# Splitting a division wait, setting a sum aside, and moving a projection ahead of the weighted sums

## The diff under test

Four things are done. The wait for the division ahead of the weighted sums is split: pieces 0 to 2 wait for the last division of their own bank, and the fourth piece for the last division of all. The first sum row of an image goes to a tile of its own, `first_sum`, and is copied into `simg` one stage later, where the wait for the store now stands. On TensorE the projection comes ahead of the weighted sums. On ScalarE the eviction `high` comes between the exponents of the two head pairs of a stage, where it came after both.

```diff
--- before.py
+++ after.py
@@ -166,6 +166,7 @@
                             for k in (2, 3))
         rden = sb("rden", [128, 4, NH, 1])
         att_f = sb("att_f", [128, 4, NH, D])
+        first_sum = sb("first_sum", [128, C, 1])
         prep = att_f[:, :, :, :].rearrange("p a h d -> p (a h d)")
         ident_s, ident_h, ii_f = prep[:, 0:128], prep[:, 128:192].bitcast(F16), prep[:, 192:192 + TOK]
         norm_r = shared4[:, 2 * NPB * 256:3 * NPB * 256][:, 0:4 * C].rearrange("p (k c) -> p k c", k=4)
@@ -605,10 +606,11 @@
                             for t in (probs, probs_h):
                                 ins = s.activation(t[:, u % NPB, :], ps[:, EXP_BANK + u % 2, :], ACT.Exp, bias=shift[:, 0:1])
                             ins.then_inc(S["p_ready"], 1)
+                            if next_row and st < 3 and u % 2 == 0:
+                                high(row + 1, (n + 1) % 2, st)
                             if behind and u == 2:
                                 high_rows(row - 1, last_row)
                         if next_row and st < 3:
-                            high(row + 1, (n + 1) % 2, st)
                             if st == 1:
                                 masked_keys_high(row + 1, (n + 1) % 2)
                         if st == 3:
@@ -803,7 +805,7 @@
 
             def local_sum(n, m, q):
 
-                rows = simg[:, :, m * 4 + q + 2:m * 4 + q + 3]
+                rows = first_sum[:, :, :] if m == 0 and q == 0 else simg[:, :, m * 4 + q + 2:m * 4 + q + 3]
                 v.tensor_tensor(rows, local_parts[:, 0, :].unsqueeze(2), tl_r[:, :].unsqueeze(2), ALU.add)\
                     .then_inc(S["lc_own"], 1)
                 dve.wait_ge(S["lc_own"], n + 1)
@@ -856,8 +858,6 @@
                             low(row + 1, nr, st)
                         if n >= 2 or not start:
                             pair = b * NPAIR + (n - 2) * 4 + st
-                            if n == 2 and st == 0:
-                                dve.wait_ge(S["sum_st"], b * 16 + 16)
                             dve.wait_ge(S["lc_mm"], pair + 1)
                         if behind and st == 0:
                             normalise_fourth(row - 1, 1)
@@ -868,6 +868,10 @@
                                 group_spread(b + 1, group_cols)
                             if more and n == 5 and st == 1:
                                 group_var(b + 1, group_cols)
+                            if n == 2 and st == 1:
+                                dve.wait_ge(S["sum_st"], b * 16 + 16)
+                                dve.wait_ge(S["lc_ev"], pair)
+                                v.tensor_copy(simg[:, :, 2:3], first_sum[:, :, :])
                             local_sum(pair, (n - 2) % NWR, st)
                         if next_row and st == 0:
                             masked_queries(row + 1, nr)
@@ -1097,7 +1101,7 @@
                     pe.wait_ge(S["conv_lo"], it * 3 + 3)
                 if u % (HP // 2) == 0:
 
-                    pe.wait_ge(S["att_done"], it * 2 + 2 + u // (HP // 2))
+                    pe.wait_ge(S["att_done"], it * 2 + 1 + u // (HP // 2) + (3 in pieces))
                 pe.wait_ge(S["pl_ready"], it * HP + u + 1)
                 h0 = 2 * (u % (HP // 2))
                 for a in pieces:
@@ -1169,14 +1173,6 @@
                         products(r, us, rn, un)
                         for u in us:
                             subtracted(row, u)
-                        for pieces in ((0, 1, 2), (3,)):
-                            if pieces == (3,) and (n >= 2 or not start):
-                                pe.wait_ge(S["lc_ev"], b * NPAIR + (n - 2) * 4 + st)
-                            for u in us:
-                                if st:
-                                    weighted(row, r, u - 2, pieces)
-                                elif behind:
-                                    weighted(row - 1, 1 - r, HP - 2 + u, pieces)
                         if st < 3 and next_row:
                             if st == 0:
                                 pe.wait_ge(S["xl_done"], row + 2)
@@ -1188,6 +1184,14 @@
                             pe.wait_ge(S["conv_lo"], (row + 1) * 3 + (3 if next_row else 0))
                             mm3(staging, wpre_h[:, :], wpre_l[:, :], window_order(xh, n), window_order(xl, n))\
                                 .then_inc(S["pre_mm"], 1)
+                        for pieces in ((0, 1, 2), (3,)):
+                            if pieces == (3,) and (n >= 2 or not start):
+                                pe.wait_ge(S["lc_ev"], b * NPAIR + (n - 2) * 4 + st)
+                            for u in us:
+                                if st:
+                                    weighted(row, r, u - 2, pieces)
+                                elif behind:
+                                    weighted(row - 1, 1 - r, HP - 2 + u, pieces)
                         if more and n == 5 and st < 2:
                             pe.wait_ge(S["lc_ev"], b * NPAIR + (n - 2) * 4 + st)
                             (group_mean, group_variance)[st](b + 1, group_cols)
```

## What the kernel has to compute

```python
def block(x):                       # x: 8 x 128 x 64 x 64, f32
    h = group_norm(x)               # 32 groups
    local = bn(conv1x1(h, w_pre))
    local = concat(bn(conv3x3(local[:, :43], dilation=1)),
                   bn(conv3x3(local[:, 43:86], dilation=2)),
                   bn(conv3x3(local[:, 86:], dilation=3)))
    q, k, v = windows(conv1x1(h, w_qkv))     # 8x8 windows, 16 heads of 8
    p = softmax(q @ k.T * 8 ** -0.5 + bias)
    out = unwindow(p @ v)
    out = avgpool_8x1(out) + avgpool_1x8(out) + local
    out = bn(conv1x1(depthwise_8x8(out), w_pw))
    return x + out
y = block(x)
return y + conv3x3(group_norm(y), int4_weights(w1))
```

## Baseline

| | before |
|---|---|
| median of 3 runs | 2352.33 us (2351.31 to 2356.57) |
| profiled execution | 2347.61 us, span 2345.8 us |
| TensorE matmul busy | 2124.6 us (91%) |
| VectorE busy | 1578.8 us (67%) |
| ScalarE busy | 1382.1 us (59%) |
| GpSimd busy | 1054.3 us (45%) |
| exponents, L606, one pass of 128x512 | 687 ns mean, 1024 of them |

### One profiled run, no edit

How to read it: one execution, slowest core, us unless ns; L and a number is a source line. 1 busy time by engine, 2 the same in 40 slices (tenths; PEclk the granted TensorE clock), 3 DMA queues, 4 the chain that set the end, 5 groups by cost and what they waited for, 6 DMA issues and landing times.

```text
span 2345.8 us, 111743 instructions
## 1 busy us (share of the span) xinstructions
PE 2124.6 (91%) x49547; PEld 1625.0 (69%) x49547; DVE 1578.8 (67%) x3269; ACT 1382.1 (59%) x2305; POOL 1054.3 (45%) x941
## 2 busy tenths in 40 slices
PE   0599989998999999899989989998987999699999
PEld 0377777776777777777777767777777999244444
DVE  5667777776777777777777777776653443566674
ACT  0677777776777777678767777787742343011110
POOL 3255655564555555565556555555552334100000
PEclk9999999999999999999999999999999999799999
DMA  3100020002001000200010020001017999445441
GB/s 111 38 4 4 4 80 4 4 5 79 4 4 54 30 4 5 79 4 4 15 70 4 5 80 4 4 4 44 4 39 184 272 272 298 126 144 170 150 136 63
DMA packets 119592, 152.87 MB, mean 65 GB/s; under 512 B 6586, under 2 KB 106598, under 8 KB 114918
## 3 DMA queue, kind: packets, MB, share of 16 engines
q1 hardware_dynamic: 83424, 126.72, 17.4%
q10 hardware_dynamic: 35718, 19.51, 3.0%
HBM read 92.82 MB, written 50.77 MB: 61 GB/s over the span
## 4 chain that ended last, share of the span: by engine, by line
PE 52%; ACT 20%; DVE 12%; issue 8%; DMA 4%; POOL 1%; ACTq 0%; DVEq 0%; SPq 0%; POOLq 0%
PE ps L995 52%; ACT shared L606 9%; ACT v_h L570 4%; ACT kmh L575 4%; DVE v_l L766 4%; DMA sum_d<-simg 3%; DVE att_f L790 1%; DVE simg L807 1%; DVE simg L810 1%; ACT shared L588 1%; ACT kh L565 1%; DMA shared<-in_x 1%; DVE qm L772 1%; DVE rden L786 1%; DMA out_y<-shared 1%
## 5 line engine op out<-in xcount | busy, mean ns | idle before, releaser
L471 POOL TENSOR_TENSOR shared<-shared 128x512 f16<-128x512 f32 x512 | 593.0, 1160 | 734.9 <-ACT shared L606 734.8
L606 ACT ACTIVATE shared<-ps,shift 128x512 f32<-128x512 f32 (+1 forms) x1024 | 626.4, 687 | 379.8 <-PE ps L995 377.6
L995 PEld LDWEIGHTS ps<-wl,shared 128*128 128x128 f16 x9216 | 407.9, 101 | 55.4 <-issue 9.3
L995 PE MATMUL ps<-wl,shared 128*128 128x86 f16 (+1 forms) x9216 | 422.9, 206 | 9.5 <-DVE simg L810 6.1
L781 DVE TENSOR_REDUCE nmx<-ps 128x8 f16<-128x512 f32 x512 | 328.2, 682 | 24.3 <-PE ps L995 18.9
L995 PE MATMUL ps<-v_h,shared 128*128 128x36 f16 x4096 | 209.3, 179 | 91.2 <-DVE att_f L790 45.7
L484 POOL TENSOR_TENSOR shared<-shared,edge_s 128x512 f16<-128x512 f16 x256 | 267.1, 1065 | 0.0
L995 PE MATMUL ps<-shared,pool_s 128*128 128x256 f16 x2048 | 266.4, 273 | 0.0
L995 PE MATMUL ps<-shared,w1t 128*128 128x512 f16 x1152 | 259.5, 382 | 4.5 <-DVE shared L964 4.5
L995 PEld LDWEIGHTS ps<-qh,kmh 32*128 32x128 f16 x4096 | 179.5, 93 | 109.5 <-issue 109.5
L995 PEld LDWEIGHTS ps<-v_h,shared 128*128 128x128 f16 x4096 | 176.4, 96 | 113.4 <-DVE att_f L790 52.6
(11 more groups left out here) (150 smaller groups left out, 4294.3 us busy)
## 6 DMA issues: line engine op xcount, KB each, us to landing
x_s<-in_x SPq DMA_DIRECT2D x8, 2048.0 KB, 13.3
shared<-in_x SPq DMA_DIRECT2D x32, 512.0 KB, 3.8
out_y<-shared SPq DMA_DIRECT2D x32, 512.0 KB, 2.6
sum_d<-simg SPq DMA_DIRECT2D x7, 2304.0 KB, 8.9
shared<-sum_d SPq DMA_DIRECT2D x24, 504.0 KB, 4.2
dw_d<-v_h ACTq DMA_DIRECT2D x32, 256.0 KB, 7.3
dw_d<-v_l ACTq DMA_DIRECT2D x32, 256.0 KB, 7.1
shared<-dw_d SPq DMA_DIRECT2D x4, 2048.0 KB, 11.5
```

The source lines that it names most:

```text
L471: g.tensor_tensor(probs_l[:, u % NPB, :], probs[:, u % NPB, :], probs_h[:, u % NPB, :], ALU.subtract)\
L606: ins = s.activation(t[:, u % NPB, :], ps[:, EXP_BANK + u % 2, :], ACT.Exp, bias=shift[:, 0:1])
L995: return nc.tensor.matmul(o, l, r, start=start, stop=stop, **kw)
```

## Forecast, written ahead of the run

The prediction took TensorE to set the pace in the kernel's first half, busy 91% of the span. It summed 2352 - 30 - 66 + 29 + 3 = 2288 us, with 2258 to 2322 us as the range.

## Timing with the edit

Run time went down by 3.3%.

The kernel after takes 2279.06 us (2271.41 to 2282.27, four runs) against 2354.45 us before (2351.31 to 2358.79): a ratio of 0.967, with a 95% interval of 0.964 to 0.971, or 75 us less. The profiled execution took 2271.41 us.

A forecast was written before the change was run, and what follows sets the result against it.

The forecast's parts named there:

- 30 (store): VectorE's seven waits for the store of simg, matched by 30.1 us of TensorE waits; the set-aside sum removes them.
- 66 (division and sum rows): TensorE's waits ahead of the weighted sums: most of 45.7 us for the division plus 20.8 us for sum rows given back.
- 29 (stage 0): First projection of a row waits for staged rows: 0.15 us in half of 64 rows, 0.75 us in the others, 29 us lost.
- 3 (copies): Copies of the set-aside sum on VectorE: seven times some 0.4 us, counted as 3 us lost.
- The slower way that was feared: Late second exponents and staged rows cost TensorE 1.8 us in each of 64 rows: 115 us against 96 gained, about 2371 us.
- the division came late because v_l stood idle for v_h: v_l idled 2.05 us for v_h, which began after four exponent passes; eviction after two starts about 1.2 us earlier.
- the first three pieces no longer wait: At the weighted sums, division and sum rows end before the fourth piece asks; gives back most of 66 us.
- gives back nearly all of the 30 us: Set-aside sum moves the store's wait one quarter row later, about 6 us, against a mean wait of 5.5 us.

## Afterwards

### Why the time fell by 75 us, and which steps of the forecast held

The forecast was 2288 us, as 2352 - 30 (store) - 66 (division and sum rows) + 29 (stage 0) + 3 (copies). The measured 2279.06 us is 9 us below it. The direction and the size were right; two of the reasons given were not, the one for the split wait and the one for the store. The slower way that was feared, late second exponents and staged rows at 1.8 us a row, showed only as the 0.25 to 0.38 us of stage 0. (The 91% that the forecast gives for the first half is TensorE's share of the whole span; from 300 to 1500 us it was 94%.)

**The main cause: the division became early because ScalarE evicts v between the two exponents.** In the kernel before, TensorE waited at stage 3 of every window row: v_h came after four exponent passes, VectorE's v_l waited 2.05 us for it, the division and the sum rows stood behind v_l, and the weighted sums behind both. Moving the eviction alone, with everything else as before, took 47.9 us off (2351.99 to 2304.11 us) and left, from 300 to 1500 us, one wait of 2.9 us for the division and one of 0.2 us for the sum rows, where 31.8 us in 46 waits and 10.5 us in 47 had stood; 10.4 us of waits for late exponents came in their place. The whole change with the eviction put back took 2297.94 us, 18.9 us more than the 2279.04 us that the change took on the same chip with the eviction early (and the wait unsplit, which makes no difference, below). The step "the division came late because v_l stood idle for v_h" held, and so did the size: stage 3 lost 8.7 us per image of eight rows, 71 us over all images, where 66 were foretold. That size is the early eviction together with the projection moved ahead: with the eviction alone stage 3 stayed 0.3 us a row longer.

**The split wait did nothing; the step "the first three pieces no longer wait" named no gain.** Alone it left the time at 2348.96 against 2349.12 us: the wait for the division fell from 45.7 to 3.4 us and the wait for the sum rows, which follow the division on VectorE, rose from 20.8 to 88.5 us (some 24 us of that are waits behind a store, which the trace of the kernel before has under "issue"). Taken out of the whole change it cost nothing measurable (ratio to before 0.969 against 0.967, inside both intervals).

**With the eviction early, the projection ahead of the weighted sums moved time rather than saved it.** It is the weaker remedy for the same wait. With the eviction late, stage 3 of ordinary rows still fell from 6.89 to 6.25 us, and the three other edits together took 51.2 us off (2349.12 to 2297.94 us), 26 us more than the set-aside sum alone; what the projection gives without the split was not tried. It also lets ScalarE evict without the 0.34 us of idle time that the early eviction alone shows. But the first projection of a row now meets the staged rows that VectorE has just written, and stage 0 grew by 0.25 to 0.38 us. A row from the group that also normalises takes 24.51 us with the early eviction alone and 24.44 us in the kernel after, an ordinary one 24.25 and 24.16 us: less than 0.1 us a row is left of it once the eviction is early. The set-aside alone (25.3 us) and the early eviction alone (47.9 us) add up to 73.2 us, as much as the whole change to within the intervals.

**The stage 0 loss was foreseen and over-sized.** The term was 29 us, from 0.15 us in half the rows and 0.75 us in those in which ScalarE delays the staged rows. Measured: 0.25 us in three rows of an image and 0.38 us in four, 17.4 us over all images. The reason given held: TensorE's first projection of a row starts 0.10 us after VectorE has written the staged rows. That term, 11.6 us too large, is more than the 9 us by which the time came out lower.

**The set-aside sum gave 25.3 us, near the 27 us of the sum (30 less 3 for copies), but for another reason.** The step "gives back nearly all of the 30 us" took the store's wait for TensorE's idle time alone. The wait cost more: stage 1 of the row behind the store took 13.18 us where other rows take 5.97 us, 49 us over seven images. Some 4.4 us each time was idle time. The rest, up to 2.8 us, has two causes that overlap. TensorE's clock fell to half after the wait, for some 7 us in four of the seven rows and half as long in the other three. In those three the stage was nearly as long all the same, since TensorE then waited 0.5 to 1.0 us for VectorE's maxima, which stood behind the masking of q; in the row behind the store that took 4.54 us in place of 1.21 us. The clock weighs more: with the early eviction alone, where the masking took 1.13 us in that row and the wait for the store was kept, stage 1 still took 12.61 us.

Only half of the 7.2 us came back. With the wait gone TensorE stood still for its own reasons beside the store's traffic: ten times in the whole change, 18.8 us in all, and six times, 12.6 us, with the set-aside sum alone, with the clock at half for a while after some of these gaps. They fit a lack of instructions (last section). With store and load cut to 1.6% of their bytes, both stages fell to the 5.97 and 5.99 us of other rows, and the kernel to 2256.84 us although its first image lost 6.9 us to a fill. Two errors cancelled, a wait priced by its idle time alone and a wait taken as wholly removed: that 25.3 us came out near 27 us is luck.

### What to carry to other kernels

When an in-order engine's wait is followed by a second one on work that the same producer does later, loosening the first only renames the idle time; look for the head of the chain, here one eviction behind two exponents it did not depend on. Moving work ahead to fill a wait brings its own waits with it: check what the moved work needs. And a wait that hides behind a transfer can hide another cost of the same transfer, which shows once the wait is gone.

### What the runs showed of the hardware that was not expected

**The clock after a wait for a store.** Busy time, granted clock and DMA share around one store in the kernel before (windows: stretch and its length; busy time of TensorE, its weight loads, VectorE, ScalarE, GpSimd; granted clock, DMA share, GB/s):

```profile
756.00:760.00 4.00, 3.41 (x114) 2.49 (x111) 1.40 (x3) 0.94 (x3) 2.88 (x3) 1.00 1.12 414
760.00:763.00 3.00, 0.00 (x0) 0.00 (x0) 0.04 (x1) 0.46 (x1) 1.15 (x1) 1.00 0.81 305
763.00:766.00 3.00, 2.13 (x27) 1.23 (x28) 2.89 (x7) 1.78 (x3) 1.59 (x2) 0.51 1.00 426
766.00:769.00 3.00, 3.00 (x39) 2.90 (x38) 3.00 (x4) 2.72 (x5) 2.81 (x3) 0.50 0.05 16
769.00:772.00 3.00, 3.00 (x83) 1.96 (x81) 2.50 (x6) 0.43 (x1) 0.00 (x0) 0.85 0.00 0
```

TensorE stands still for about 4.4 us, and the 6 us behind that run at 0.50 to 0.51, the 1.2 GHz level: an estimate of 3 us lost here, half the time at half the clock. In the rows in which the clock came back after half that time, half of this was lost by the same estimate. From 300 to 1500 us the mean granted clock was 0.98 before and 1.00 after. The Trainium skill, "TensorE: Matmul & The Clock Gate", section "HAM oscillation — how this bites in real kernels", describes the same pattern, a wait on a DMA in every turn of a loop that starts the next turn at half clock; the trace agrees.

**VectorE beside GpSimd after the same wait.** VectorE's masking of q, delayed by the wait, fell into GpSimd's work:

```profile
764.42 4.54 DVE L772 TENSOR_SCALAR qm<-qh,hmask_s 128x512 f16<-128x512 f16 x4
```

GpSimd was busy for 4.46 us of these 4.54 us, and so in all seven such rows. In the other rows the same four instructions took 1.21 us with 0.27 us of GpSimd beside them, and in the rows behind a store of the kernel after 1.73 us with 0.79 us. The time grows with the overlap; no run changed the overlap alone.

**Gaps behind a store that fit code loading.** The second new kind of "issue" in the kernel after looks like TensorE out of instructions. It stood still ten times for 0.6 to 2.4 us, 18.8 us in all, in stages 1 and 2 of the row behind a store. One of them (TensorE, timeline) falls between two matmuls of one product, where the program waits for no semaphore:

```profile
732.31 0.18 PE L999 MATMUL ps<-v_l,shared 128*128 128x36 f16 x1
734.06 0.22 PE L999 MATMUL ps<-v_h,shared 128*128 128x36 f16 x2 [1.57 <-issue]
```

The same in windows of 1 us (columns as above):

```profile
732.00:733.00 1.00, 0.49 (x5) 0.20 (x2) 1.00 (x4) 1.00 (x3) 0.18 (x1) 1.00 0.52 127
733.00:734.00 1.00, 0.00 (x0) 0.00 (x0) 1.00 (x3) 1.00 (x3) 1.00 (x2) 1.00 1.03 428
734.00:735.00 1.00, 0.94 (x32) 0.94 (x33) 0.23 (x1) 1.00 (x3) 1.00 (x1) 1.00 0.85 360
```

In the trace's DMA packets each of the ten gaps ends 1.2 to 1.4 us after a 16 KB packet of the instruction queue has landed (here the packet ended at 732.64 us and TensorE went on at 734.06 us), while such packets land only every 4.5 us on average. The six gaps with the set-aside sum alone end 1.3 to 1.5 us after one. With little traffic the gaps behind the store are gone. That the packet carries TensorE's next instructions is inferred from this timing; no record says so. In the kernel before, such a packet landed within the standstill for the store, or just ahead of it, in four of the seven rows, so a gap could not have shown there by itself.

The Trainium skill, "Runtime: NRT & Kernel Launch", section "Instruction fetch mechanics", says that an engine's sequencer fetches its code in 16 KiB blocks over a DMA queue of its own and that the cost is mostly hidden; here, from 300 to 1500 us, it is hidden in the other rows and not beside a 2.3 MB store and a 2 MB load. The run with little traffic shows that the transfers are the cause. Writes alone suffice for such gaps: while that run filled the sums in its first image, with the 16 DMA engines busy nearly throughout, TensorE had five more, of 0.4 to 3.6 us, each ending 1.2 to 1.5 us after an instruction packet. Which of the two transfers causes the ten gaps was not tried.
